# The first batch tile's features loaded in two parts instead of three, with the first weights ahead of the second part

### What does this kernel compute?

```python
gram = jnp.einsum('bnd,bmd->bnm', x, x)          # x: (2048, 32, 64)
pairs = gram[:, _IU, _JU]                        # 496 pairs
flat = x.reshape(x.shape[0], -1)                 # (2048, 2048)
h = _batchnorm(jax.nn.relu(flat @ W1 + b1), g1, beta1)    # W1: (2048, 1024)
h = _batchnorm(jax.nn.relu(h @ W2 + b2), g2, beta2)       # W2: (1024, 512)
hof = h @ W3 + b3                                         # W3: (512, 64)
return jnp.concatenate([hof, pairs], axis=1) @ Wc + bc    # (2048, 1)
```

### Which lines change?

The features of the first batch tile come in two parts of eight k-tiles instead of three of four, four and eight, in both half-tiles. A part of four k-tiles is moved in pieces of 512 bytes, one of eight in pieces of 1 KB. In SyncE's queue the order before is W1 tile 0, part 0, tiles 1 and 2, part 1, tiles 3 to 7, part 2, tiles 8 to 15; after it is W1 tile 0, part 0, tiles 1 to 4, part 1, tiles 5 to 15. ScalarE issues its quarters of the second part after the split of W1's tile 2, and no longer those of a part after tile 0. The rows of W1 that make up a k-tile follow the parts, so that the k-tiles 0 to 7 now come from W1's first 1024 rows together. Everything else is as before.

```diff
--- before.py
+++ after.py
@@ -59,15 +59,14 @@
 WARM_UP = 22
 NC = NF * (NF - 1) // 2
 C_AT = KT - 6
-X_PART1_AT = 3
-X_PART2_AT = 8
+X_PART1_AT = 5
 PAR_AT = 5
 WC_AT = 8
 W_AHEAD, W_LEAD = 4, 3
 X_HALF1_AT = 6
 LEFT_AT = 5
 LEFT, RIGHT = slice(0, NT // 2), slice(NT // 2, NT)
-PARTS = ((0, 4), (4, 8), (8, KT))
+PARTS = ((0, KT // 2), (KT // 2, KT))
 PART_OF = [i for i, (lo, hi) in enumerate(PARTS) for _ in range(lo, hi)]
 TURNED_EARLY = KT // 2
 QUAD = P // TILES
@@ -274,10 +273,7 @@
             for k in range(1, X_PART1_AT):
                 load_w1(0, k)
             load_part(sp, 0, 1, (0, 1))
-            for k in range(X_PART1_AT, X_PART2_AT):
-                load_w1(0, k)
-            load_part(sp, 0, 2, (0, 1))
-            for k in range(X_PART2_AT, KT):
+            for k in range(X_PART1_AT, KT):
                 load_w1(0, k)
                 if k == WC_AT:
                     sp.dma_start(wc_pairs, Wc[HO:HO + NC, :].rearrange("a o -> o a").to_broadcast([P, NC])
@@ -460,8 +456,8 @@
 
             for k in range(KT):
                 hi_of_w1(0, k)
-                if k in (0, 2):
-                    load_part(act, 0, 1 + k // 2, (2, 3))
+                if k == 2:
+                    load_part(act, 0, 1, (2, 3))
                 if X_HALF1_AT <= k < X_HALF1_AT + len(PARTS):
                     load_part(act, 1, k - X_HALF1_AT, (2, 3))
                 hi_of_x(0, k, True, slice(0, HB), first=True)
```

### What did one profiled run look like?

One profiled execution on the slowest core, in us unless ns is written; L12 is line 12 of the kernel. 1 busy time (PEld: TensorE's weight loads), 2 busy tenths in 40 slices (PEclk: granted clock), 3 DMA queues, 4 the chain that ended last, 5 costly groups with the idle time before them and its releaser, 6 DMA issues.

```text
span 486.4 us, 7366 instructions
## 1 busy us (share of the span) xinstructions
PE 480.0 (99%) x2360; PEld 405.6 (83%) x2360; DVE 347.5 (71%) x592; ACT 167.6 (34%) x291; POOL 168.4 (35%) x154
## 2 busy tenths in 40 slices
PE   9999999999999999999999999999999999999996
PEld 8899888888888888888888888888888888888885
DVE  4996898799768985799889625833785484542576
ACT  4642733241113222253324223322433373342321
POOL 5994799954443344677970000000000000000000
PEclk9999999999999999999999999999999999999999
DMA  8999638700680049623920391087022000000000
GB/s 237 319 272 284 210 79 201 155 0 1 141 207 0 0 102 277 165 82 98 275 40 1 76 239 32 0 182 163 0 59 114 16 1 1 0 0 0 1 1 2
DMA packets 31636, 49.06 MB, mean 101 GB/s; under 512 B 2764, under 2 KB 11128, under 8 KB 31608
## 3 DMA queue, kind: packets, MB, share of 16 engines
q1 hardware_dynamic: 20368, 31.94, 25.8%
q10 hardware_dynamic: 11240, 16.78, 14.5%
HBM read 48.70 MB, written 0.01 MB: 100 GB/s over the span
## 4 chain that ended last, share of the span: by engine, by line
PE 93%; DVE 2%; DMA 2%; SPq 2%; issue 0%; ACT 0%; DVEq 0%; ACTq 0%
PE ps L539 29%; PE ps L541 29%; PE ps L540 29%; PE ps L566 3%; PE ps L565 3%; DMA h<-in_L_rec_W_dram 2%; SPq L270 1%; DVE x_hl L723 1%; SPq L247 1%; DVE sum_in L942 0%; PE ps L617 0%; DVE st L884 0%; ACT x_raw L525 0%; PE ps L651 0%; PE ps L656 0%
## 5 line engine op out<-in xcount | busy, mean ns | idle before, releaser
L539 PE MATMUL ps<-x_hl,w_hl 128*128 128x512 f32 (+1 forms) x576 | 211.1, 367 | 1.6 <-DVE x_hl L723 1.5
L540 PE MATMUL ps<-x_hl,w_hl 128*128 128x512 f32 (+1 forms) x576 | 210.4, 365 | 0.0
L541 PE MATMUL ps<-x_hl,w_hl 128*128 128x512 f32 (+1 forms) x576 | 210.4, 365 | 0.0
L539 PEld LDWEIGHTS ps<-x_hl,w_hl 128*128 128x128 f32 x576 | 108.5, 188 | 19.7 <-ACT x_hl L406 1.2
L541 PEld LDWEIGHTS ps<-x_hl,w_hl 128*128 128x128 f32 x576 | 108.5, 188 | 17.5
L540 PEld LDWEIGHTS ps<-x_hl,w_hl 128*128 128x128 f32 x576 | 108.5, 188 | 17.5
L406 ACT CAST x_hl<-xT 128x512 fp32r<-128x512 f32 (+1 forms) x96 | 56.0, 585 | 151.0 <-PE ps L541 80.9
L723 DVE TENSOR_TENSOR x_hl<-xT,x_hl 128x512 fp32r<-128x512 f32 (+1 forms) x96 | 70.5, 736 | 48.7 <-ACT x_hl L406 47.0
L362 POOL TENSOR_TENSOR w_hl<-h,w_hl 128x512 fp32r<-128x512 f32 x48 | 70.4, 1478 | 16.8 <-ACT w_hl L400 15.7
L723 DVE TENSOR_TENSOR x_hl<-h,x_hl 128x512 fp32r<-128x512 f32 (+1 forms) x48 | 41.5, 866 | 27.7 <-ACT x_hl L406 26.1
L368 POOL TENSOR_TENSOR xT<-xT,x_hl 128x512 f32<-128x512 f32 x32 | 43.4, 1357 | 37.2 <-DVE x_hl L723 37.2
(11 more groups left out here) (103 smaller groups left out, 353.1 us busy)
## 6 DMA issues: line engine op xcount, KB each, us to landing
h<-in_L_rec_W_dram SPq DMA_DIRECT2D x48, 256.0 KB, 6.1
x_raw<-in_r_x_dram SPq DMA_DIRECT2D x12, 1024.0 KB, 10.1
x_raw<-in_r_x_dram ACTq DMA_DIRECT2D x12, 1024.0 KB, 15.8
x_raw<-in_r_x_dram ACTq DMA_DIRECT2D x8, 256.0 KB, 10.2
x_raw<-in_r_x_dram SPq DMA_DIRECT2D x8, 256.0 KB, 8.9
x_raw<-in_L_rec_W_dram SPq DMA_DIRECT2D x1, 2048.0 KB, 9.1
x_raw<-in_r_x_dram ACTq DMA_DIRECT2D x8, 128.0 KB, 6.7
x_raw<-in_r_x_dram SPq DMA_DIRECT2D x8, 128.0 KB, 8.9
```

The source lines that it names most:

```text
L539: pe.matmul(acc, w_hi_ap, x_hi_ap, start=start, stop=False)
L540: pe.matmul(acc, w_hi_ap, x_lo_ap, start=False, stop=False)
L541: return pe.matmul(acc, w_lo_ap, x_hi_ap, start=False, stop=stop)
```

### How fast was the old version?

| | before |
|---|---|
| time, median of three | 488.86 us |
| the profiled execution: its time, its span | 488.1 us, 486.4 us |
| TensorE busy in the span | 480.0 us (99%) |
| VectorE, ScalarE, GpSimd busy | 71%, 34%, 35% |
| granted TensorE clock | 1.000 |
| HBM read | 48.70 MB, 100 GB/s over the span |

### What did the forecast say?

TensorE, busy for 99% of the span, was taken as the bound, with transfers setting the pace in the opening. A start 1.2 us later less 0.8 us of idle time gave 0.4 us more: 489.2 us, range 488.0 to 490.6 us.

### What happened to the run time?

The kernel needs nearly the same time, 0.38% more.

The changed kernel is slower. Its median is 491.69 us (20 runs, 490.83 to 492.66) against 489.23 us for the kernel before in the same runs (20 runs, 488.24 to 492.91); the ratio is 1.0038, with a 95% interval of 1.0022 to 1.0054 (the quotient of the two medians, 1.0050, lies inside it). The profiled span grew from 486.4 to 489.5 us. All of it arises before the "third tile" begins. That is the name here for TensorE's third pass over the 16 k-tiles: the first two are the half-tiles of the first batch tile, the third is the first one of full width, 512 rows.

A forecast was written before the change was run, and what follows sets the result against it.

The forecast's parts named there:

- The place of the loss: Opening of the kernel: the change acts only where TensorE, busy for 99% of the span, still waits for first data.
- the price of the start: Opening: 0.5 MB more ahead of the start, 1.4 to 2.2 us at 230 to 360 GB/s, put at 1.0 to 1.6 us.
- The discount for larger pieces: First part of x: pieces of 1 KB instead of 512 bytes may give back some of the 1.4 to 2.2 us.
- The gain: Behind TensorE's start: most of the 0.83 us of idle time goes, counted as 0.8 us.
- W1's tile 5: Behind 3.25 MB, in at about 13 us, just in time for a sixth k-tile near 16.5 us; nothing added.
- no part is waited for until the ninth k-tile: Behind the start: W1's tiles 1 to 4 land in a row, so no wait for x before the ninth k-tile.
- The way to the other side: Opening: larger pieces speed the queues, the start moves only 0.5 us, no wait remains; 488.2 us or a little less.

### Why was the prediction wrong?

**The place of the loss was right.** The prediction had the change act only in the opening, as a later start against a wait behind it that goes away, carried to the end by a TensorE that is busy for 99% of the span. From the start of the third tile (TensorE's first pass of full width, at 57.06 us before) to the end the kernel takes 429.3 us before and after. It forecast 0.4 us more, 489.2 us, inside 0.2%; measured were 491.69 us against 489.23 us, a ratio of 1.0038 (1.0022 to 1.0054), and 491.69 us is beyond the range of 488.0 to 490.6 us.

**The main cause of the measured time** is two delays in the opening, which share the loss about equally in the timed runs. TensorE's first real matmul came 2.90 us later, priced at 1.0 to 1.6 us; and a wait of 0.99 us for the second part of x appeared, priced at nothing. With ScalarE's half of the second part issued early again, and nothing else changed, the wait was gone and the ratio fell from 1.0038 to 1.0017 (1.0003 to 1.0031), 489.93 against 489.12 us.

**The step that failed first: the price of the start.** The change puts 0.5 MB more of x ahead of the start. The prediction worked this out as 1.4 to 2.2 us, from the 230 to 360 GB/s of slices in which W1's tiles and x moved mixed, and then took it down to 1.0 to 1.6 us because the pieces are of 1 KB and no longer of 512 bytes. Measured were 2.90 us: TensorE began at 10.81 us, not 7.91 us, and VectorE at 9.37 us, not 6.38 us. What made the first part late is its size:

- With the new order of W1 alone VectorE began at 6.33 us; with six k-tiles instead of four in the first part of the kernel before it began at 8.64 us.
- The discount for larger pieces had no ground: with the larger first part in pieces of 512 bytes VectorE began at 9.17 us, no later than with pieces of 1 KB.
- The rate was lower than the one taken. The slices in which the rest of the first part moves run at 216 to 224 GB/s, which by an estimate makes 2.4 us of 0.5 MB (0.52 MB over 220 GB/s) where 2.99 us were measured at VectorE. With all that follows held back in SyncE's queue 2.15 us of them stayed; the other 0.84 us go with the transfers behind the first part.

The rate is not the whole price, however. By the same 220 GB/s the two k-tiles more of the variant with six, 0.25 MB, would cost 1.2 us, and VectorE was 2.26 us late. Why x moves at that rate and why the delay does not grow with the bytes stays open: dealing the quarters to the two queues in another way moved VectorE's start only from 8.53 to 8.36 us (the rest held back) and from 9.37 to 8.80 us (not held back), and in either deal the last quarter of 32 partitions moves alone.

**The gain was sized right.** The prediction let the 0.83 us of idle time behind the start go; 0.12 us of it were left in the first 5.62 us of TensorE's work.

**The step that was missing: a new wait for the second part.** The prediction looked at W1's tile 5 as the place of a new wait and gave it nothing. Tile 5 came later than the 13 us forecast, ScalarE split it at 15.42 us, but it was in time for a sixth k-tile that itself began only at 18.41 us. What came too late was the second part of x. ScalarE's half of it was issued at 10.59 us; the kernel before issued its half of the part with the same k-tiles at 7.96 us. In both kernels that issue stands behind the split of W1's tile 2, and ScalarE gets there only after it has waited for the first part, so it slid along with the start. The part was in at 21.61 us. VectorE turns k-tile 8 before it finishes k-tile 7, so TensorE was idle for 0.99 us before its eighth k-tile. Moving this one issue to a place behind W1's tile 0 took the wait away, and the third tile began at 58.67 us, not 60.18 us. The prediction said that no part is waited for until the ninth k-tile, and did not ask when that part would be there.

**The sum with the measured terms:** 2.90 us for the start, less about 0.7 us for the wait that goes, plus 0.99 us for the new one, gives 3.2 us; the third tile began 3.12 us later and the profiled span is 3.1 us longer. The medians differ by 2.46 us, less than that: the profiled execution of the kernel before, at 488.1 us, was one of its faster ones. The same kind of sum fails for the variant with six k-tiles in the first part: 2.17 us for TensorE's start less 0.79 us for the wait that goes is 1.4 us, and its ratio of 0.9999 (0.9984 to 1.0013) allows 0.6 us at most. So what a later start costs by itself is less well known than the profile of the changed kernel suggests.

**The way to the other side** that the prediction named, larger pieces that speed up the queues, did not occur: pieces of 512 bytes gave 9.17 us and pieces of 1 KB 9.37 and 9.11 us in two executions with the same opening.

**The granted clock** is no part of the cause in the changed kernel as far as the timed runs tell: 13 executions have a mean clock of 0.995 to 0.997 and 7 one of 0.999 to 1.000, and their mean times, 491.79 and 491.67 us, are the same within the scatter. With ScalarE's issue early again the two kinds differ by 0.86 us (490.51 against 489.65 us). A likely reason is that the slow stretch falls ahead of the wait for the second part and is hidden by it; no profile of such an execution of the changed kernel shows this. The Trainium skill, TensorE: Matmul & The Clock Gate, section What's actually happening, has TensorE fall to half its clock when idle. One execution, with six k-tiles in the first part, fits it: TensorE was idle for 2.14 us up to 10.08 us, and the granted clock was 0.50 from 11.80 to 14.90 us. Another, with the first part in pieces of 512 bytes, was idle for 2.31 us at the same place and stayed at 1.00.

### What carries over to other kernels?

Price bytes that are added ahead of a start by the rate of the very slices in which such bytes move, not by the mean of a stretch in which other transfers run along; here that was 220 and not 300 GB/s, and even so it gave 2.4 of the 2.99 us. Take nothing off for a form of transfer that no row shows to be faster. Then, for each transfer that a late engine issues, ask what this engine waits for before it gets there, and which step of the consumer's program order will meet the wait: a load issued behind the first consumption inherits the delay of the first load. Bringing forward data that is needed later, to close a small gap, pays only if the start does not pay for it.

### What did the runs show of the hardware that was not expected?

- With nothing but the first part of x in flight, in pieces of 1 KB, the rate was 193 to 225 GB/s from 5.75 to 7 us, after about 350 GB/s at 4 us; with the quarters dealt so that both queues wrote to both halves of the partitions it was 230 to 254 GB/s in the same slices. In both runs the quarters of a queue landed one behind the other, at 7.42 and 8.50 us and at 7.35 and 8.34 us for SyncE's.
- A transfer whose source was arranged with an outermost dimension of 4 kept the transfer engines busy for two to three tenths at 92 to 125 GB/s, and made the whole kernel 2.7% slower.
- After 2.14 us of idle time before the first real matmul (at 10.08 us), TensorE ran from 11.80 to 14.90 us at a granted clock of 0.50. After 1.71 us at the same place in the changed kernel's profile, and after 2.31 us with pieces of 512 bytes, it stayed at 1.00: the length of this gap alone does not tell which it will be.
